# Converting the next sequence's tokens at the end of a step instead of at its beginning, in a transformer kernel that is one hand-ordered pipeline

## Chip, cores, metric

One core of one Trainium2 chip runs the kernel. The metric is the device time of one execution in microseconds (us). The engines are named as in the profile: PE (TensorE, matmuls), PEld (its weight loads), ACT (ScalarE), DVE (VectorE), POOL (GpSimd) and SP (SyncE, which here only issues transfers).

## What is computed

The input is 8 sequences of 512 tokens with 128 features, in fp32. Stage 1 is a layer norm and a causal attention with 16 heads of 8. Stage 2, where the change lies, starts from another layer norm and runs six layers of local attention and feed-forward:

```python
for i in range(DEPTH):                                   # DEPTH = 6
    x = attn_layer(shift_tokens(x), Wqkv[i], q_scale[i], k_scale[i], Wo[i]) + x
    x = ffn_layer(shift_tokens(x), ln_g[i], ln_b[i], W1[i], b1[i], W2[i], b2[i]) + x
```

`shift_tokens` moves half of the features by one token. `attn_layer` projects to q, k and v (16 heads of 64), normalises q and k, applies a rotary embedding with scales, and lets each window of 32 tokens attend to itself and to the window before.

## The kernel before, in words

Everything stays in SBUF between the layers. Each engine has its own instruction stream, in the order in which the code writes it, and the streams meet at semaphores.

In a layer of stage 2 each sequence is worked in `STEPS` = 8 steps. Step p takes one quad of heads (of four) and one half of the 512 tokens. The steps are a software pipeline: in one step, PE projects q and k of the newest item (L1209 to L1211) and v (L1179 to L1181), the item before it (`LAG_MIX`) gets its rotary sums and its squared norms, the one before that its normalised q and k (`LAG_NORM`, L779), the third its scores and exponentials (`LAG_SCORE`), the fourth its transposed probabilities and the product with v (`LAG_VALUE`), the fifth the output projection (`LAG_WO`). The order in a step is:

- PE: scores (L1152, L1162), transposes of half 0 (L1142), v (L1179 to L1181), the sums of squares over the heads (L1195, which waits for POOL's `sqadd_done`), transposes of half 1 (L1142, `transposes(1)`), the projections, probabilities by v (L1230), output projection (L1242).
- ACT: copy of the transposes of half 0 (L886), four exponentials (L895), copy of v (L918), copy of the transposes of half 1 (L886), four exponentials, `Square` of the fresh projections (L931), `Ln` and `Exp` that make the inverse norm (L937, L940), copy of y (L948).
- DVE: row minima of the scores for both halves (L1016), normalised q and k (L779, from two SBUF tensors), a floor under the norms (L1052), two reciprocals of the softmax sums (L1023, `rden`), and the two rotary products, which read the projections in PSUM (L1070, L1075).
- POOL: sum of the squares (L819, `sqadd`), two rotary sums (L797, `rotate`), and the two normalisations of probabilities (L806, `normalise`).

The projections take their tokens as two parts that add up to fp32: `xs_high` (ACT, `tokens_high`, L903, a rounded copy of 128x544 values) and `xs_rest` (POOL, `tokens_rest`, L810, the raw tokens minus `xs_high`). Both are double buffered by sequence. Those of sequence s + 1 are made while sequence s is worked, in step `XS_STEP` = 3, and PE waits for `xs_rest` in step 0 of sequence s + 1 (L1173). SP loads the raw tokens after step 0 of sequence s, and overwrites them after step 0 of s + 1, behind a wait for `xs_rest` (L718).

The first sequence of each layer fills the pipeline: its step 3 has the first scores and step 4 the first transposes. At the other end of the pipeline the layer goes over into the feed-forward part.

Of the kernel before, what the change touches and what calls it, by code (L numbers as in the profile page):

```python
# [26 lines left out]
NSEQ, SEQ, DIM = 8, 512, 128  # L27
# [555 lines left out]
XS_STEP = 3  # L583
# [5 lines left out]
def build_stage2(nc, d, res_sb, u_sb, out, depth):  # L589

    with ExitStack() as st:
# [78 lines left out]
        def steps(l, body):  # L670

            for s in range(NSEQ):
                for p in range(STEPS):
                    body(l, s, p, s == 0)
            for p in range(WO_STEP + 1):
                body(l, NSEQ, p, False)

        def live(s, p, lag, first):

            if first:  # L680
                return p >= lag
            return p < lag if s == NSEQ else True

        def step_no(l, s, p):
            return l * (NSEQ * STEPS) + s * STEPS + p

        def place(p, lag):

            m = (p - lag) % STEPS
            return m // 2, m % 2, m % 2  # L690
# [90 lines left out]
        @block.gpsimd  # L781
        def _(pool):
            pool.memset(xs_raw[:, WIN:WIN + 1], 0.0).then_inc(S["zeroed"], 1)
            pool.memset(xf[:, 0:1], 0.0).then_inc(S["zeroed"], 1)
            pool.memset(qk[:, :, :, :, 0:WIN].rearrange("p a i c t -> p (a i c) t"), 0.0).then_inc(S["zeroed"], 1)
            pool.memset(mean_w[:, :], 1.0 / DIM).then_inc(S["consts"], 1)
            pool.memset(eps[:, :], EPS).then_inc(S["consts"], 1)
            pool.memset(ln_shift[:, :], 0.5 * float(np.log(LN_SCALE))).then_inc(S["consts"], 1)
            pool.wait_ge(S["consts"], 3)

            def step(l, s, p, first):
                n = step_no(l, s, p)

                def rotate(half):

                    par = place(p, LAG_MIX)[2]
                    nc.gpsimd.tensor_tensor(rotated[:, par, :, half, :], rotated[:, par, :, half, :],  # L797
                                            by_sin[:, :, 1 - half, :], (ALU.subtract, ALU.add)[half])\
                      .then_inc(S["add_done"], 1)

                def normalise(h):
                    m, par = n - LAG_SCORE, place(p, LAG_SCORE)[2]
                    pool.wait_ge(S["rden_done"], 2 * m + (h + 1))
                    part = probs[:, par, h, :, :]
                    by = rden[:, par, h, :].unsqueeze(2).to_broadcast([P, NB, KEYS])
                    nc.gpsimd.tensor_tensor(part, part, by, ALU.mult).then_inc(S["probs_done"], 1)  # L806

                def tokens_rest(of):
                    pool.wait_ge(S["xs_high"], l * NSEQ + of + 1)
                    nc.gpsimd.tensor_tensor(xs_rest[:, of % 2, :], xs_raw[:, :], xs_high[:, of % 2, :].bitcast(F32),  # L810
                                            ALU.subtract).then_inc(S["xs_rest"], 1)

                if first and p == 0:
                    tokens_rest(0)
                if live(s, p, LAG_MIX, first):

                    m = n - LAG_MIX
                    pool.wait_ge(S["sq_done"], m + 1)
                    nc.gpsimd.tensor_tensor(sq[:, :, 0, :], sq[:, :, 0, :], sq[:, :, 1, :], ALU.add)\  # L819
                      .then_inc(S["sqadd_done"], 1)  # L820
                    pool.wait_ge(S["prod_done"], 2 * m + 2)
                    rotate(0)
                    rotate(1)
                if p == XS_STEP and s < NSEQ - 1:
                    tokens_rest(s + 1)
                if live(s, p, LAG_SCORE, first):
                    normalise(0)
                    normalise(1)

            def tables(l):  # L830

                pool.wait_ge(S["attn_w"], l * (16 * N_ATTN_DMA) + 16 * N_ATTN_DMA)
                for half in (1, 0):
                    for i in range(2):
                        by = qk_scale[:, 2 * i + half:2 * i + half + 1].to_broadcast([P, SEQ])
                        for t in (rot_cos, rot_sin):
                            nc.gpsimd.tensor_tensor(t[:, i, half, :], t[:, i, 0, :], by, ALU.mult)\
                              .then_inc(S["tables"], 1)
                    if half:
                        pool.wait_ge(S["tables"], l * 8 + 4)  # L840


            tables(0)
            if depth > 1:
                with pool.Fori(0, depth - 1) as l:
                    steps(l, step)
                    tables(l + 1)

                    nc.gpsimd.tensor_copy(in_rows(w_high[:, :]), w_raw).then_inc(S["w_high"], 1)
                    pool.wait_ge(S["w_high"], l + 2)  # L850

                    pool.wait_ge(S["f_xa"], l * NSEQ + NSEQ)
                    nc.gpsimd.tensor_tensor(in_rows(w_rest[:, :]), w_raw, in_rows(w_high[:, :].bitcast(F32)), ALU.subtract)\
                      .then_inc(S["w_rest"], 1)
            steps(depth - 1, step)

        @block.scalar
        def _(act):
# [13 lines left out]
            def step(l, s, p, first):  # L872
# [28 lines left out]
                def tokens_high(of):  # L901
                    act.wait_ge(S["xs_in"], (l * NSEQ + of) * 64 + 64)
                    nc.scalar.activation(xs_high[:, of % 2, :], xs_raw[:, :], ACT.Copy).then_inc(S["xs_high"], 1)  # L903

                if first and p == 0:
                    tokens_high(0)
                if p == XS_STEP and s < NSEQ - 1:
                    tokens_high(s + 1)
                if ln and p == LN_STEP + 2:
                    inverse_std(f)  # L910
                if live(s, p, LAG_VALUE, first):
# [30 lines left out]
                if live(s, p, LAG_VALUE, first):  # L942
                    m = n - LAG_VALUE
                    act.wait_ge(S["pv_done"], m + 1)

                    if not (first and p < LAG_VALUE + 2):
                        act.wait_ge(S["wo_done"], m - 1)
                    nc.scalar.activation(y[:, place(p, LAG_VALUE)[2], :, :],  # L948
                                         vy_bank[:, :].rearrange("p (a t) -> p a t", a=2), ACT.Copy)\
                      .then_inc(S["y_done"], 1)  # L950

            def ffn_gate(f):
                for c, (_, m) in enumerate(CHUNKS):
                    act.wait_ge(S["f_up"], f * NC + (c + 1))
                    nc.scalar.activation(gate[c][0:m, :], up_bank[c][1][0:m, :], ACT.Gelu,
                                         bias=vec[0:m, 2 + NC + c:3 + NC + c]).then_inc(S["f_gate"], 1)
# [19 lines left out]
        def _(dve):  # L976
# [23 lines left out]
            def ffn_hidden(f, par):  # L1000

                for c, (_, m) in enumerate(CHUNKS):
                    dve.wait_ge(S["f_gate"], f * NC + (c + 1))
                    nc.vector.scalar_tensor_tensor(hid[par][c][0:m, :], up_bank[c][0][0:m, :], vec[0:m, 2 + c:3 + c],
                                                   gate[c][0:m, :], ALU.add, ALU.mult).then_inc(S["f_hid"], 1)

            def step(l, s, p, first):
# [54 lines left out]
                if full:  # L1062
                    _, half, par = place(p, 0)
                    toks = slice(half * TOKS, (half + 1) * TOKS)

                    dve.wait_ge(S["sq_done"], n + 1)

                    if not (first and p < 2):
                        dve.wait_ge(S["norm_done"], n - 1)
                    nc.vector.tensor_tensor(rotated[:, par, :, :, :], proj_ps[:, :, :, :], rot_cos[:, :, :, toks],  # L1070
                                            ALU.mult).then_inc(S["prod_done"], 1)

                    if not (first and p == 0):
                        dve.wait_ge(S["add_done"], 2 * n)
                    nc.vector.tensor_tensor(by_sin[:, :, :, :], proj_ps[:, :, :, :], rot_sin[:, :, :, toks],  # L1075
                                            ALU.mult).then_inc(S["prod_done"], 1)
# [327 lines left out]
```

## Time and profile before

| what | value |
|---|---|
| time, median of 3 runs | 4365.89 us |
| lowest and highest run | 4365.57 and 4371.49 us |
| the profiled execution: its time, its span | 4371.49 us, 4369.6 us |
| busy: PE, PEld, DVE, ACT, POOL | 94%, 73%, 69%, 77%, 68% of the span |
| mean granted PE clock | 0.988 of full speed |
| L903 on ACT (48 of them) | 0.645 us each |
| L810 on POOL (48 of them) | 1.338 us each |

The profiled execution is the slowest of the three, 5.6 us above the median. The span runs from the first to the last instruction. Busy shares are means over a whole execution; what a delay costs is read where the delay falls. In a timeline row the first number is the start from the beginning of the span, the second the length, both in us; a bracket at the end is the idle time before it and what ended it. On ACT, DVE and POOL one instruction may be recorded as starting a little before the one ahead of it ends.

### The profile page before, as it was taken

Reading aid. Unit: us, or ns where it says so; the run is one execution under the profiler, and the core shown is the slowest. Engines: PE = TensorE matmul, PEld = TensorE weight load, DVE = VectorE, ACT = ScalarE, POOL = GpSimd, SP = SyncE. Lnnn points to the kernel's source line nnn. Section 1 sums busy time; section 2 is a strip of 40 time slices with the busy share of each in tenths; the row PEclk is TensorE's granted clock in tenths of the full one; section 3 lists DMA queues with packets and bytes.
Section 4 is the critical chain, followed back from the end, with each engine's and each line's share of the span. In section 5 each row is a group of like instructions: output and inputs, shape, how many; then the busy total and the mean of one; then the engine's idle time right before and its main releaser. Section 6 shows DMA issues by size and latency. Waiting matters only on the chain.

```text
span 4369.6 us, 144659 instructions
## 1 busy us (share of the span) xinstructions
PE 4120.8 (94%) x55776; PEld 3186.0 (73%) x55776; DVE 3020.2 (69%) x4910; ACT 3367.6 (77%) x10760; POOL 2986.9 (68%) x2582
## 2 busy tenths in 40 slices
PE   6888886999999999999999999999899999999998
PEld 3555554888857888758888578888488886688884
DVE  6778774777746777657777567777377775677773
ACT  5787885888857888748888568888488887588883
POOL 4667675777737777647777467777387775577771
PEclk9999998999999999999999999999999999999999
DMA  1000002111111111011111111111111111111110
GB/s 33 1 2 1 1 2 60 34 36 35 31 43 40 34 33 38 23 54 35 36 33 33 45 34 36 35 33 29 50 33 35 33 33 51 30 33 35 36 31 24
DMA packets 87730, 139.46 MB, mean 32 GB/s; under 512 B 26224, under 2 KB 33648, under 8 KB 86768
## 3 DMA queue, kind: packets, MB, share of 16 engines
q1 hardware_dynamic: 87024, 129.85, 12.0%
q8 instruction: 467, 7.65, 0.8%
q14 instruction: 239, 1.96, 0.2%
HBM read 26.26 MB, written 2.10 MB: 6 GB/s over the span
## 4 chain that ended last, share of the span: by engine, by line
PE 74%; issue 6%; POOL 2%; ACT 1%; DVE 1%; DMA 0%; SPq 0%; POOLq 0%; ACTq 0%; DVEq 0%
PE s_bank L1162 13%; PE s_bank L1230 10%; PE s_bank L1242 9%; PE s_bank L1142 9%; PE s_bank L1195 7%; PE s_proj L1209 4%; PE s_proj L1210 4%; PE s_proj L1211 4%; PE s_bank L1152 3%; PE s_bank L1179 2%; PE s_bank L1181 2%; PE s_bank L1128 2%; PE s_bank L1180 2%; PE s_bank L1272 1%; PE s_proj L1128 1%
## 5 line engine op out<-in xcount | busy, mean ns | idle before, releaser
L797 POOL TENSOR_TENSOR s_rotated<-s_rotated,s_by_sin 128x512 f32<-128x512 f32 x768 | 1258.7, 1660 | 344.3 <-DVE s_by_sin L1075 344.3
L895 ACT ACTIVATE s_probs<-s_bank,s_neg_max 128x96 f32<-128x96 f32 x3072 | 997.9, 345 | 9.3 <-DVE s_neg_max L1016 9.1
L806 POOL TENSOR_TENSOR s_probs<-s_probs,s_rden 128x384 f32<-128x384 f32 x768 | 658.0, 861 | 408.7 <-DVE s_rden L1023 407.7
L886 ACT ACTIVATE s_probs_t<-s_bank 96x512 f32<-96x512 f32 x768 | 459.6, 598 | 457.9 <-PE s_bank L1142 457.9
L1070 DVE TENSOR_TENSOR s_rotated<-s_proj,s_cos 128x1024 f32<-128x1024 f32 x384 | 470.3, 1225 | 306.0 <-ACT s_sq L931 306.0
L895 ACT ACTIVATION_READ_ACCUMULATOR s_probs<-s_bank,s_neg_max 128x1 f32 x3072 | 653.7, 213 | 0.0
L779 DVE TENSOR_TENSOR s_qk<-s_rotated,s_inv_norm 128x1024 f32<-128x1024 f32 x384 | 636.2, 1657 | 0.0
L1162 PEld LDWEIGHTS s_bank<-s_qk 32*64 32x64 f32 x24576 | 524.9, 132 | 123.1 <-issue 123.1
L1162 PE MATMUL s_bank<-s_qk 32*64 32x96 f32 x24576 | 597.3, 245 | 0.0
L211 POOL TENSOR_TENSOR s_probs<-s_probs,s_rden 128x384 f32<-128x384 f32 (+3 forms) x512 | 407.0, 803 | 203.9 <-DVE s_rden L404 200.1
L819 POOL TENSOR_TENSOR s_sq<-s_sq 128x512 f32<-128x512 f32 x384 | 491.5, 1280 | 40.7 <-ACT s_sq L931 40.7
L1142 PE MATMUL s_bank<-s_ident,s_probs 128*96 128x128 f32 x3072 | 478.1, 278 | 15.0 <-ACT s_probs_t L886 15.0
L1023 DVE RECIPROCAL s_rden<-s_den 128x4 f32<-128x4 f32 x768 | 131.0, 171 | 521.7 <-ACT s_probs L895 521.7
L1230 PE MATMUL s_bank<-s_probs_t,s_v 96*64 96x64 f32 x12288 | 446.1, 226 | 27.0 <-ACT s_probs_t L886 24.5
L1209 PE MATMUL s_proj<-s_xs_high,s_w_high 128*128 128x256 f32 x1536 | 468.8, 305 | 0.0
L1075 DVE TENSOR_TENSOR s_by_sin<-s_proj,s_sin 128x1024 f32<-128x1024 f32 x384 | 466.5, 1215 | 0.0
L1230 PEld LDWEIGHTS s_bank<-s_probs_t,s_v 96*64 96x64 f32 x12288 | 395.6, 139 | 83.1 <-ACT s_probs_t L886 21.5
L931 ACT ACTIVATE s_sq<-s_proj 128x1024 f32<-128x1024 f32 x384 | 402.4, 1048 | 49.2 <-PE s_proj L1211 49.2
L1242 PE MATMUL s_bank<-s_y,s_wo 128*128 128x256 f32 x1536 | 440.3, 410 | 0.0
L1016 DVE TENSOR_REDUCE s_neg_max<-s_bank 128x4 f32<-128x384 f32 x768 | 391.4, 552 | 69.2 <-PE s_bank L1162 66.9
L1210 PE MATMUL s_proj<-s_xs_rest,s_w_high 128*128 128x256 f32 x1536 | 436.3, 284 | 0.0
L1211 PE MATMUL s_proj<-s_xs_high,s_w_rest 128*128 128x256 f32 x1536 | 433.2, 282 | 0.0
(116 smaller groups left out, 8361.0 us busy)
## 6 DMA issues: line engine op xcount, KB each, us to landing
s_v<-s_v SPq DMA_DIRECT2D x384, 128.0 KB, 2.2
s_v<-s_v SPq DMA_DIRECT2D x384, 64.0 KB, 2.0
s_qk<-f_wqk SPq DMA_DIRECT2D x6, 1024.0 KB, 5.6
s_xs_raw<-u SPq DMA_DIRECT2D x48, 128.0 KB, 2.5
s_xf<-u SPq DMA_DIRECT2D x48, 128.0 KB, 2.2
s_xs_raw<-u SPq DMA_DIRECT2D x48, 127.8 KB, 2.5
s_xf<-u SPq DMA_DIRECT2D x48, 127.8 KB, 2.4
s_qk<-f_wv SPq DMA_DIRECT2D x6, 512.0 KB, 6.2
```

The costliest lines, as they stand in the source:

```text
L779: return nc.vector.tensor_tensor(qk[:, quad % 2, :, :, at:at + TOKS], rotated[:, par, :, :, :], by, ALU.mult)
L797: nc.gpsimd.tensor_tensor(rotated[:, par, :, half, :], rotated[:, par, :, half, :], by_sin[:, :, 1 - half, :], (ALU.subtract, ALU.add)[half])\
L806: nc.gpsimd.tensor_tensor(part, part, by, ALU.mult).then_inc(S["probs_done"], 1)
L819: nc.gpsimd.tensor_tensor(sq[:, :, 0, :], sq[:, :, 0, :], sq[:, :, 1, :], ALU.add)\
L895: last = nc.scalar.activation(probs[:, par, h, b, :], score_bank[h][:, b * KEYS:(b + 1) * KEYS], ACT.Exp, scale=-1.0, bias=neg_max[:, par, ...
L1142: last = nc.tensor.transpose(tr_bank[0:KEYS, b * P:(b + 1) * P], probs[:, par, h, b, :], ident[:, :])
L1162: last = nc.tensor.matmul(score_bank[h][HD * i:HD * (i + 1), b * KEYS:(b + 1) * KEYS], qk[rows, quad % 2, 0, c, WIN + at:WIN + at + BLK], ...
L1209: nc.tensor.matmul(proj_ps[:, i, c, :], w[0], xs_high[:, s % 2, at:at + TOKS], start=True, stop=False)
L1210: nc.tensor.matmul(proj_ps[:, i, c, :], w[0], xs_rest[:, s % 2, at:at + TOKS], start=False, stop=False)
L1211: last = nc.tensor.matmul(proj_ps[:, i, c, :], w[1], xs_high[:, s % 2, at:at + TOKS], start=False, stop=True)
L1230: last = nc.tensor.matmul(vy_bank[HD * h:HD * (h + 1), to:to + BLK], v[0:KEYS, cols, half * NB + b, at:at + HD], probs_t[0:KEYS, pair, b, ...
L1242: last = nc.tensor.matmul(wo_bank[:, half * TOKS:(half + 1) * TOKS], wo[:, 2 * quad + pair, :], y[:, par, pair, :], start=(p == LAG_WO and ...
```

## The change

`tokens_rest(s + 1)` moves from between POOL's rotary sums and its normalisations to behind the normalisations of the same step. `tokens_high(s + 1)` moves from the beginning of ACT's step to its end. Both stay in step 3. The calls for the first sequence of a layer (`tokens_high(0)`, `tokens_rest(0)`) stay. So 7 x 6 = 42 of the 48 pairs are moved. No instruction is added or removed, and no wait is written anew: POOL's wait for `xs_high` (L809) and ACT's for the raw tokens (L902) move along.

```diff
@@ POOL, step @@
                     rotate(0)
                     rotate(1)
-                if p == XS_STEP and s < NSEQ - 1:
-                    tokens_rest(s + 1)
                 if live(s, p, LAG_SCORE, first):
                     normalise(0)
                     normalise(1)
+                if p == XS_STEP and s < NSEQ - 1:
+                    tokens_rest(s + 1)
@@ ACT, step @@
                 if first and p == 0:
                     tokens_high(0)
-                if p == XS_STEP and s < NSEQ - 1:
-                    tokens_high(s + 1)
                 if ln and p == LN_STEP + 2:
                     inverse_std(f)
@@ ACT, end of step @@
                                          vy_bank[:, :].rearrange("p (a t) -> p a t", a=2), ACT.Copy)\
                       .then_inc(S["y_done"], 1)
+                if p == XS_STEP and s < NSEQ - 1:
+                    tokens_high(s + 1)
```

## Rows read from the trace of the kernel before

**Rows 1.** The page: span, busy shares, granted clock in 40 slices

```profile
span 4369.6 us, 144659 instructions
...
PE 4120.8 (94%) x55776; PEld 3186.0 (73%) x55776; DVE 3020.2 (69%) x4910; ACT 3367.6 (77%) x10760; POOL 2986.9 (68%) x2582
...
PEclk9999998999999999999999999999999999999999
```

**Rows 2.** Windows: busy time of each engine over one sequence of layer 0

```profile
1117.40:1183.00 65.60, 65.53 (x1048) 55.44 (x1044) 48.78 (x69) 56.33 (x189) 50.98 (x42) 1.00 0.13 30
```

**Rows 3.** Waits of PE in layer 0, from 732 to 1312 us: us in total, times, longest

```profile
PE s_bank L1195 <- POOL s_sq L819: 0.7, 1, 0.7
```

**Rows 4.** Timeline of PE, step 4 of the same sequence

```profile
1126.26 0.64 PE L1142 MATMUL s_bank<-s_ident,s_probs 128*96 128x128 f32 x4
...
1127.20 0.40 PE L1181 MATMUL s_bank<-s_w_high,s_xs_rest 128*128 128x512 f32 x1
1127.44 1.02 PE L1195 MATMUL s_bank<-s_sq,s_same_head 128*128 128x256 f32 x4
...
1132.40 0.49 PE L1152 MATMUL s_bank<-s_band_b,s_ident_b 128*128 128x384 bf16 x2
```

**Rows 5.** Timeline of ACT, into step 3 and into step 4

```profile
1117.30 0.58 ACT L948 ACTIVATE s_y<-s_bank 128x512 f32<-128x512 f32 x1
1117.78 0.65 ACT L903 ACTIVATE s_xs_high<-s_xs_raw 128x544 fp32r<-128x544 f32 x1
...
1125.25 0.57 ACT L948 ACTIVATE s_y<-s_bank 128x512 f32<-128x512 f32 x1
1127.00 0.59 ACT L886 ACTIVATE s_probs_t<-s_bank 96x512 f32<-96x512 f32 x1 [1.17 <-PE s_bank L1142]
```

**Rows 6.** Timeline of POOL, steps 3 and 4

```profile
1122.06 1.35 POOL L810 TENSOR_TENSOR s_xs_rest<-s_xs_raw,s_xs_high 128x544 fp32r<-128x544 f32 x1
...
1124.93 1.28 POOL L819 TENSOR_TENSOR s_sq<-s_sq 128x512 f32<-128x512 f32 x1
...
1131.40 0.83 POOL L806 TENSOR_TENSOR s_probs<-s_probs,s_rden 128x384 f32<-128x384 f32 x1 [0.56 <-DVE s_rden L1023]
```

**Rows 7.** Timeline of DVE, steps 3 and 4

```profile
1123.20 0.18 DVE L1023 RECIPROCAL s_rden<-s_den 128x4 f32<-128x4 f32 x1 [1.56 <-ACT s_probs L895]
...
1127.32 1.59 DVE L779 TENSOR_TENSOR s_qk<-s_rotated,s_inv_norm 128x1024 f32<-128x1024 f32 x1
```

**Rows 8.** Timelines of POOL and DVE, step 3: two rotary sums and L779

```profile
1118.59 3.52 POOL L797 TENSOR_TENSOR s_rotated<-s_rotated,s_by_sin 128x512 f32<-128x512 f32 x2 [1.02 <-DVE s_by_sin L1075]
...
1119.83 2.28 POOL L797 TENSOR_TENSOR s_rotated<-s_rotated,s_by_sin 128x512 f32<-128x512 f32 x1
...
1119.36 1.58 DVE L779 TENSOR_TENSOR s_qk<-s_rotated,s_inv_norm 128x1024 f32<-128x1024 f32 x1
```

**Rows 9.** Timelines of ACT, DVE and PE, first sequence of layer 1

```profile
1340.52 0.72 ACT L940 ACTIVATE s_inv_norm<-s_inv_norm,s_ln_shift 128x512 f32<-128x512 f32 x1
...
1343.20 2.15 DVE L779 TENSOR_TENSOR s_qk<-s_rotated,s_inv_norm 128x1024 f32<-128x1024 f32 x1
...
1343.09 1.13 PE L1195 MATMUL s_bank<-s_sq,s_same_head 128*128 128x256 f32 x4 [0.66 <-POOL s_sq L819]
```

**Rows 10.** PE after long waits (timeline); then windows, granted clock third from last

```profile
2543.04 1.94 PE L1195 MATMUL s_bank<-s_sq,s_same_head 128*128 128x256 f32 x4 [1.76 <-POOL s_sq L819]
...
1945.64 0.59 PE L1152 MATMUL s_bank<-s_band_b,s_ident_b 128*128 128x384 bf16 x2 [1.92 <-ACT s_probs L895]
...
2554.47 0.48 PE L1152 MATMUL s_bank<-s_band_b,s_ident_b 128*128 128x384 bf16 x2 [2.07 <-ACT s_probs L895]
...
2543.00:2547.00 4.00, 3.96 (x16) 3.59 (x16) 2.76 (x3) 0.39 (x1) 2.90 (x2) 0.57 0.23 53
1329.15:1331.75 2.60, 2.56 (x16) 2.17 (x16) 2.60 (x3) 0.39 (x1) 1.50 (x1) 1.00 0.35 80
1945.60:1949.70 4.10, 4.06 (x71) 3.44 (x72) 3.12 (x5) 2.05 (x3) 4.10 (x5) 0.58 0.17 38
```

## Prediction, made before the change was built or run

> **What bounds the kernel now.** I read the page first [rows 1]: PE is busy 94% of the span, the others 68 to 77%, and the granted clock is full nearly everywhere. A share over the whole span says little about one place, so next come the windows of one sequence of stage 2 [rows 2]: of 65.60 us PE is busy 65.53, ACT 56.33, POOL 50.98, DVE 48.78. In such a sequence PE never stops, and the others have 9 to 17 us of slack in eight steps, one to two per step. Then the waits of PE [rows 3]: for the sum of squares that POOL delivers (L1195 behind L819) PE waits once in all of layer 0, 0.7 us. So PE sets the pace, and the question is whether the moved work makes it wait. That is read from the timelines of the four engines around steps 3 and 4 [rows 4 to 7], as it is there that everything moves. I compared this place in all the layers: 36 of the 42 moved pairs lie in sequences with the pattern shown (start times relative to L903 agree within 0.2 us), 6 in the first sequences of the layers [rows 9].
>
> **What the change leaves alone.** ACT does L903 (0.65 us [rows 5]) at the end of step 3 instead of at its beginning. Both places are gaps in which ACT afterwards waits for PE's transposes: the next copy, L886, waits 1.17 us at the start of step 4 [rows 5], which covers 0.65. So ACT delays nobody there; without this cover it would cost 42 x 0.65 = 27 us. Taking L903 out of the beginning of step 3, and L810 (1.35 us [rows 6]) out from before the normalisations, brings ACT and POOL forward, but PE has no idle time in that step that this could give back: 65.53 of 65.60 us [rows 2]. Gain 0. SP's queue is not passed by anything: its next wait for `xs_rest` comes in step 0 of the next sequence, four steps of about 8 us later, and so does PE's.
>
> **What is late now.** L810 needs L903's result. Before, L903 began at 1117.78, and L810 at 1122.06, long after it: POOL never waited for it here. Now L903 is the last thing of ACT's step. Step by step, in the times of [rows 4 to 8]:
>
> 1. The copy of y runs from 1125.25 to 1125.82 [rows 5]. An instruction on ACT begins 0.10 before the end of its predecessor (1117.30 + 0.58 against 1117.78 [rows 5]), so L903 runs from 1125.72 to 1126.37. A hand-over between engines takes about 0.10 (transposes end at 1126.26 + 0.64 = 1126.90 [rows 4], the copy starts at 1127.00 [rows 5]). L903's result is seen at 1126.47.
> 2. POOL has ended its normalisations by then: the last `rden` comes at 1123.38 [rows 7], plus 0.10 and 0.83 is 1124.31. It would go on with L819, the sum of squares, at 1124.93 [rows 6] or sooner. In the new order it stands in front of L810's wait until 1126.47, and L810 takes until 1127.81 (1.34). Queued behind it on POOL are L819 and the rotary sums; PE waits for L819.
> 3. DVE reaches L779 at 1127.32 [rows 7], while L810 runs. What then happens is seen one step earlier [rows 8]. L779 is recorded at 1119.36, during the first rotary sum (1118.59 plus 1.28), and ends at 1120.94, 1.08 after that sum ended at 1119.87. The second sum, recorded at 1119.83 behind L779, takes 2.28 and ends 1.17 after L779. The two engines take turns here, in order of arrival, and none runs beside the other. So L779 runs from 1127.81 to 1128.89, and L819, which arrives at 1127.77, ends at 1128.89 + 1.17 = 1130.06.
> 4. PE, which has reached L1195 at 1127.44 [rows 4], starts it at 1130.16: a wait of 2.7 us, where it needed L819 by then and had it from 1126.21 (1124.93 + 1.28 [rows 6]). The margin was 1.2, the delay is 3.9.
>
> The Trainium skill (SBUF — State Buffer, section "SBUF: two separate sides") says the same of step 3 as a rule: the port pair that VectorE and GpSimd share is an exclusive lock, held for a whole instruction, against a VectorE operation with two SBUF inputs too. With the lock L819 ends at 1130.06, and without it at 1129.05. The sum by the one is 106 us before clock effects, by the other 70. The trace agrees with the lock, by the 2.28 against 1.28 us [rows 8].
>
> Does the lateness go on? After the wait all of PE's later work moves by 2.7, and what the others do behind it too. POOL ends L819 at 1130.06, both rotary sums (2.5) at 1132.6, one normalisation at 1133.4, and the second one is due at 1131.40 + 2.7 = 1134.1 [rows 6]. So POOL has caught up before step 5, and there is one wait per sequence. It is not absorbed later, since PE has no idle time in the rest of the sequence.
>
> 36 x 2.7 = 97 us.
>
> In the six first sequences there is no copy of y yet. `Exp` ends at 1341.24 [rows 9], so L903 runs from 1341.14 to 1341.79, L810 from 1341.89 to 1343.23. L819 arrives at 1343.19, and L779 at 1343.20 [rows 9]: a tie. If L819 is first it ends at 1344.47 and PE starts at 1344.57 instead of 1343.09, 1.5 us later; if L779 is first, 2.5. I take 1.5: 6 x 1.5 = 9 us; the other bound is 15.
>
> **The clock.** PE at full clock runs at 2.4 GHz, and at the other level at 1.2. After waits of 1.76 and 1.92 us the granted clock was 0.57 and 0.58 over the next 4 us [rows 10]. In the window from 1329.15, which begins with the same L1195, it was 1.00, and after a wait of 2.07 us the two matmuls of L1152 took 0.48, as they do at full clock, where behind the wait of 1.92 us they took 0.59 [rows 4, 10]. So after waits of this size both happen. The new waits are longer than any of these. I take 7 in 10 for the 36, and half for the six, whose waits would be about 0.66 + 1.5 = 2.1. The price is read from the same 16 matmuls of L1195 and the projections at both levels: 4.00 us against 2.60 [rows 10], so 1.4 each. That is 25 x 1.4 + 3 x 1.4 = 39 us, with the bounds 0 and 42 x 1.4 = 59.
>
> The Trainium skill (TensorE: Matmul & The Clock Gate, section "HAM oscillation") tells of a kernel whose clock fell at every one of its waits between bursts; by that the term would be 59 instead of 39. The rows here show both outcomes, so it is a rival below.
>
> **Sum.** 97 + 9 + 39 = 145 us. On the profiled execution that is 4371.5 + 145 = 4516.5; against the median of the runs, 5.6 lower, it is 4365.9 + 145 = 4511.
>
> **Rivals.** A measurement of this kernel tells a difference of over 0.2% (8.7 us) from none.
>
> - The waits come as said and the clock stays up: 4366 + 106 = 4472. For it: the wait of 2.07 us that passed without a fall. Against it: the waits are longer. 1 in 10.
> - The waits come and the clock falls after each: 4366 + 106 + 59 = 4531. For it speaks the length of the waits. Where a fall begins relative to a wait varies, so I hold all 42 for less likely. 13 in 100.
> - No turn-taking at L779 (it gets through before L810, or L819 goes ahead of it): L819 ends at 1127.77 + 1.28 = 1129.05, PE starts at 1129.15, 1.7 late. 36 x 1.7 + 9 = 70, so 4436, and up to 4460 with some falls of the clock. It decides if DVE reaches L779 later than 1127.77, that is 0.45 later than now. 14 in 100.
> - The late POOL makes PE wait a second time, in step 5, because the rotary sums meet other DVE work: another 1.3 us each, 42 x 1.3 = 55, so 4566. Against it: 0.7 us of margin in the walk above. 5 in 100.
> - It doesn't hurt: L810 is early enough, within 0.2%. It would need L810 to end 3.9 - 1.2 = 2.7 us sooner than reckoned, and so L903 to run elsewhere than behind the copy of y. 2 in 100.
> - Faster: in the first sequences PE waits in step 3 and again in step 4 (0.66 us [rows 9]). If those waits hang on POOL's L810, and nothing replaces them, 6 x (1.35 + 0.66) = 12 us come back: 4354. It needs that POOL takes L819 before PE asks for it even in the 36 others, so a wait for L903 of under 1.2 us beyond 1124.93. 1 in 100.
>
> **How the numbers follow.** The forecast (waits of 2.7 us, the clock falling after most) has 55 in 100 and gives 4511, with 4490 to 4525 as its own range. The low end of the range, 4440, takes in the case of a clock that stays up and part of the case without turn-taking; the high end, 4550, the case of a clock that always falls with the 15 instead of the 9 us, and a little of a price above 1.4. Outside lie most of the fourth case and the last three: 2 in 10 at most. Slower has 0.97, no difference 0.02, faster 0.01.
>
> **What would show it.** L903 in step 3 begins 0.1 before the copy of y ends, and L810 begins 0.1 after L903 and is among those that waited for ACT, 42 times. PE's wait at L1195 behind L819 rises from a few to 42 times, with 2.5 us and more of idle time in the 36. L819 in step 4 is recorded with about 2.3 us instead of 1.28 in them, as it stands behind L779. The granted clock falls below the 0.988 of now, by some 30 falls; step 4 takes 10.7 us at full clock and 12 with a fall. Steps 5 to 7 and 0 to 3 keep their lengths. Stage 1 and the feed-forward parts are unchanged. The prediction is wrong if ACT reaches L903 much earlier than 1125.7 because PE and ACT are less bound to each other than I read, if POOL's wait is shorter for that reason, or if the fall of the clock is much rarer or dearer than the rows let me see.

## The result, and the profile after

The changed kernel takes 4478.94 us (median of 4 runs, 4474.06 to 4494.91) against 4365.93 us: a ratio of 1.026, with a 95% interval of 1.023 to 1.029. On another occasion, with five runs, it was 1.0255 (1.0241 to 1.0269). The kernel is 113 us slower; 145 us slower was forecast. The profiled execution of the changed kernel, at 4491.05 us, is 12 us above that median, which the clock explains further below.

The page of the changed kernel (its profiled execution has a span of 4489.2 us, 119.6 more than that of before [rows 1]) has the same work in a longer span, and POOL now has 28% of the chain that ended last (before: 2%):

```profile
span 4489.2 us, 144659 instructions
...
PE 4147.1 (92%) x55776; PEld 3193.3 (71%) x55776; DVE 3025.2 (67%) x4910; ACT 3368.8 (75%) x10760; POOL 2988.9 (67%) x2582
...
PE 37%; POOL 28%; issue 14%; DVE 2%; ACT 2%; POOLq 0%; DMA 0%; SPq 0%; ACTq 0%; DVEq 0%
```

A window over the same sequence as in [rows 2], from step 3 to the next step 3 (68.07 us instead of 65.60, PE busy for the same 65.6). The two windows begin and end at slightly different places of the step; from the first L1152 of step 3 to that of the next step 3 the sequence took 65.56 us before and takes 68.22 now:

```profile
1135.93:1204.00 68.07, 65.57 (x1040) 55.14 (x1033) 48.67 (x69) 56.26 (x189) 50.86 (x42) 1.00 0.13 29
```

Timeline of ACT there, at the end of step 3; it answers to [rows 5]. L903 begins 0.10 before the copy of y ends:

```profile
1144.15 0.58 ACT L946 ACTIVATE s_y<-s_bank 128x512 f32<-128x512 f32 x1
1144.63 0.65 ACT L903 ACTIVATE s_xs_high<-s_xs_raw 128x544 fp32r<-128x544 f32 x1
1145.90 0.59 ACT L886 ACTIVATE s_probs_t<-s_bank 96x512 f32<-96x512 f32 x1 [0.62 <-PE s_bank L1142]
```

Timeline of POOL, then of DVE, which answer to [rows 6, 7]. POOL stands still for 2.17 us in front of L810. L779 arrives at 1146.22, while L810 runs, and L819 arrives behind it and is recorded with 2.24 us instead of 1.28:

```profile
1142.36 0.83 POOL L806 TENSOR_TENSOR s_probs<-s_probs,s_rden 128x384 f32<-128x384 f32 x1 [0.58 <-DVE s_rden L1023]
1145.36 1.35 POOL L810 TENSOR_TENSOR s_xs_rest<-s_xs_raw,s_xs_high 128x544 fp32r<-128x544 f32 x1 [2.17 <-ACT s_xs_high L903]
1146.67 2.24 POOL L819 TENSOR_TENSOR s_sq<-s_sq 128x512 f32<-128x512 f32 x1
1148.87 2.51 POOL L797 TENSOR_TENSOR s_rotated<-s_rotated,s_by_sin 128x512 f32<-128x512 f32 x2
1151.34 0.82 POOL L806 TENSOR_TENSOR s_probs<-s_probs,s_rden 128x384 f32<-128x384 f32 x1
...
1146.22 1.56 DVE L779 TENSOR_TENSOR s_qk<-s_rotated,s_inv_norm 128x1024 f32<-128x1024 f32 x1
```

Timeline of PE, which answers to [rows 4]. L1195 began 0.24 us after L1181 before, and begins 2.85 after it now, with 2.46 us of idle time. So PE is 2.85 - 0.24 = 2.61 us late. From L1195 to L1230 it then takes 2.93 us against 2.92 before, and the whole step 10.68 against 8.04:

```profile
1146.11 0.40 PE L1181 MATMUL s_bank<-s_w_high,s_xs_rest 128*128 128x512 f32 x1
1148.96 1.13 PE L1195 MATMUL s_bank<-s_sq,s_same_head 128*128 128x256 f32 x4 [2.46 <-POOL s_sq L819]
...
1151.89 1.15 PE L1230 MATMUL s_bank<-s_probs_t,s_v 96*64 96x64 f32 x32
...
1153.94 0.49 PE L1152 MATMUL s_bank<-s_band_b,s_ident_b 128*128 128x384 bf16 x2
```

The waits over the whole execution (us, times, longest) say how often; the first row is PE's and answers to [rows 3], the second POOL's:

```profile
PE s_bank L1195 <- POOL s_sq L819: 122.8, 58, 2.5
...
POOL s_xs_rest L810 <- ACT s_xs_high L903: 222.1, 47, 27.4
```

The same PE wait was 25.0 us in 21 cases over the whole execution before. That is 98 us more of waiting.

In the first sequence of layer 1 (timelines of PE, POOL and DVE, which answer to [rows 9]) L819 was at the door at 1367.22, 0.04 before L779 at 1367.26. It went first and kept its 1.26 us, L779 was recorded with 2.31, and PE's idle time rose from 0.66 to 2.04:

```profile
1368.54 1.40 PE L1195 MATMUL s_bank<-s_sq,s_same_head 128*128 128x256 f32 x4 [2.04 <-POOL s_sq L819]
...
1367.22 1.26 POOL L819 TENSOR_TENSOR s_sq<-s_sq 128x512 f32<-128x512 f32 x1
...
1367.26 2.31 DVE L779 TENSOR_TENSOR s_qk<-s_rotated,s_inv_norm 128x1024 f32<-128x1024 f32 x1
```

Last, a step in which the clock fell behind the wait (timeline of PE, then windows with the granted clock third from last, the second without a fall). From the start of L1195 to that of L1230 it takes 4.29 us instead of 2.93 (1148.96 to 1151.89 above), so 1.36 more:

```profile
1707.76 2.08 PE L1195 MATMUL s_bank<-s_sq,s_same_head 128*128 128x256 f32 x4 [2.47 <-POOL s_sq L819]
...
1712.05 0.63 PE L1230 MATMUL s_bank<-s_probs_t,s_v 96*64 96x64 f32 x14
...
1707.70:1711.80 4.10, 4.04 (x19) 3.52 (x20) 0.78 (x2) 1.07 (x5) 3.28 (x4) 0.65 0.20 48
1148.95:1152.00 3.05, 3.04 (x23) 2.73 (x24) 0.78 (x2) 1.43 (x7) 3.05 (x3) 1.00 0.28 65
```

In the 36 later sequences of this execution step 4 takes 10.6 to 10.7 us (before: 7.95 to 8.24), and 12.0 to 12.2 in the 7 in which the clock fell. Without a fall that is 2.65 us more on average. In the 6 first ones it takes 9.3 (before: 7.9), and 10.8 to 10.9 in the 4 with a fall.

### The profile page after: what moved, and what is told of

Same layout as the page of the kernel before. It is cut to its first block, busy times and chain, and to the rows that moved or that the text cites. A ratio compares the mean times of both kernels' runs of the same rounds, so it can differ in the third digit from the quotient of the medians.

```text
span 4489.2 us, 144659 instructions
## 1 busy us (share of the span) xinstructions
PE 4147.1 (92%) x55776; PEld 3193.3 (71%) x55776; DVE 3025.2 (67%) x4910; ACT 3368.8 (75%) x10760; POOL 2988.9 (67%) x2582
## 4 chain that ended last, share of the span: by engine, by line
PE 37%; POOL 28%; issue 14%; DVE 2%; ACT 2%; POOLq 0%; DMA 0%; SPq 0%; ACTq 0%; DVEq 0%
POOL s_rotated L797 14%; POOL s_sq L819 7%; POOL s_probs L806 7%; PE s_bank L1162 6%; PE s_bank L1242 5%; PE s_bank L1230 5%; PE s_bank L1142 4%; PE s_bank L1195 4%; PE s_bank L1128 2%; PE s_proj L1209 2%; PE s_proj L1210 2%; PE s_proj L1211 2%; PE s_bank L1272 1%; PE s_bank L1152 1%; DVE s_qk L779 1%
## 5 line engine op out<-in xcount | busy, mean ns | idle before, releaser
L797 POOL TENSOR_TENSOR s_rotated<-s_rotated,s_by_sin 128x512 f32<-128x512 f32 x768 | 1222.4, 1612 | 341.2 <-DVE s_by_sin L1075 341.2
L779 DVE TENSOR_TENSOR s_qk<-s_rotated,s_inv_norm 128x1024 f32<-128x1024 f32 x384 | 634.9, 1653 | 0.0
L819 POOL TENSOR_TENSOR s_sq<-s_sq 128x512 f32<-128x512 f32 x384 | 526.4, 1371 | 38.9 <-ACT s_sq L929 38.9
L1195 PE MATMUL s_bank<-s_sq,s_same_head 128*128 128x256 f32 x1536 | 407.1, 388 | 122.8 <-POOL s_sq L819 122.8
L1142 PE MATMUL s_bank<-s_ident,s_probs 128*96 128x128 f32 x3072 | 483.9, 281 | 15.0 <-ACT s_probs_t L886 15.0
L1230 PE MATMUL s_bank<-s_probs_t,s_v 96*64 96x64 f32 x12288 | 444.6, 225 | 25.1 <-ACT s_probs_t L886 24.4
L1230 PEld LDWEIGHTS s_bank<-s_probs_t,s_v 96*64 96x64 f32 x12288 | 393.7, 138 | 81.0 <-ACT s_probs_t L886 21.7
```

The lines of the kernel that those rows point to most:

```text
L779: return nc.vector.tensor_tensor(qk[:, quad % 2, :, :, at:at + TOKS], rotated[:, par, :, :, :], by, ALU.mult)
L1142: last = nc.tensor.transpose(tr_bank[0:KEYS, b * P:(b + 1) * P], probs[:, par, h, b, :], ident[:, :])
L1195: last = nc.tensor.matmul(ss_bank[:, i * TOKS:(i + 1) * TOKS], same_head[:, :], sq[:, i, 0, :], start=True, stop=True)
L1230: last = nc.tensor.matmul(vy_bank[HD * h:HD * (h + 1), to:to + BLK], v[0:KEYS, cols, half * NB + b, at:at + HD], probs_t[0:KEYS, pair, b, ...
```

## The experiments

Ratios are to the kernel before, measured beside it on the same chip. Diffs are against the changed kernel where nothing else is said.

### Half of the change at a time

POOL's half alone (against the kernel before):

```diff
-                if p == XS_STEP and s < NSEQ - 1:
-                    tokens_rest(s + 1)
                 if live(s, p, LAG_SCORE, first):
                     normalise(0)
                     normalise(1)
+                if p == XS_STEP and s < NSEQ - 1:
+                    tokens_rest(s + 1)
```

> Only POOL's half of the change: L810 behind the normalisations, L903 at the beginning of ACT's step 3 as before. Theory (L810 is late because L903 is): L903 is ready long before, so L810 starts when the second normalisation ends, about 1124.3 in the times of the kernel before, ends 1125.6, and L819 ends 1126.9, before PE asks at 1127.44. No wait: ratio to before 1.000 (within 0.002). Rival (it is POOL's new order that costs, whatever ACT does): L819 comes 0.7 us later in every sequence and, with L779 in its way, PE waits 0.5 to 1 us, 20 to 40 us in all: ratio 1.005 to 1.010.

Measured: 0.9999 (0.9988 to 1.0011). POOL's new order is free, as long as `xs_high` is there. Timelines of POOL and PE: L819 runs at 1124.63 to 1125.91, and PE takes it at 1126.54 without idling.

```profile
1123.34 1.35 POOL L810 TENSOR_TENSOR s_xs_rest<-s_xs_raw,s_xs_high 128x544 fp32r<-128x544 f32 x1
1124.63 1.28 POOL L819 TENSOR_TENSOR s_sq<-s_sq 128x512 f32<-128x512 f32 x1
...
1126.54 1.02 PE L1195 MATMUL s_bank<-s_sq,s_same_head 128*128 128x256 f32 x4
```

ACT's half alone (against the kernel before, `tokens_high` moves to the end of the step, POOL as it was):

```diff
-                if p == XS_STEP and s < NSEQ - 1:
-                    tokens_high(s + 1)
                 if ln and p == LN_STEP + 2:
                     inverse_std(f)
...
                       .then_inc(S["y_done"], 1)
+                if p == XS_STEP and s < NSEQ - 1:
+                    tokens_high(s + 1)
```

> Only ACT's half: L903 at the end of step 3, L810 ahead of the normalisations as before. Theory: POOL stands from 1122.1 to 1126.5 in front of L810 and has both normalisations and L819 behind it. PE first waits 3.4 us for the transposes of step 4 (L1142 behind L806), then about 0.9 more for L819: 4.3 us x 36, and about 4 us x 6 in the first sequences, 180 us, and up to 60 more if the clock falls after each: ratio 1.041 to 1.055. Rival (ACT's place alone costs nothing, POOL has the slack to take it): ratio under 1.01.

Measured: 1.0546 (1.0528 to 1.0563), twice the slow-down of the whole change. POOL stands still for 4.35 us with both normalisations behind it, and PE waits twice in step 4, first for the probabilities (3.27), then for the sum of squares. Timelines of POOL and PE:

```profile
1163.05 1.33 POOL L810 TENSOR_TENSOR s_xs_rest<-s_xs_raw,s_xs_high 128x544 fp32r<-128x544 f32 x1 [4.35 <-ACT s_xs_high L903]
...
1166.20 0.64 PE L1142 MATMUL s_bank<-s_ident,s_probs 128*96 128x128 f32 x4 [3.27 <-POOL s_probs L806]
1168.21 2.07 PE L1195 MATMUL s_bank<-s_sq,s_same_head 128*128 128x256 f32 x4 [0.68 <-POOL s_sq L819]
```

So the cost hangs on ACT's move, and POOL's move takes half of it back.

### Late `xs_high`, but asked for later

```diff
+                if p == XS_STEP + 1 and s < NSEQ - 1:
+                    tokens_rest(s + 1)
                 if live(s, p, LAG_SCORE, first):
                     normalise(0)
                     normalise(1)
-                if p == XS_STEP and s < NSEQ - 1:
-                    tokens_rest(s + 1)
```

> ACT as in the changed kernel (L903 at the end of step 3), but POOL's L810 one step later, in step 4, between the rotary sums and the normalisations. Theory: L903 is ready by then and L810 stands where there is slack, as it did in step 3 before. No wait of PE: ratio 1.000 (within 0.002). This also says that L903 at the end of ACT's step costs nothing in itself. Rival (L903 there delays ACT's copies L886): ratio 1.003 to 1.006, 0.3 to 0.65 us x 42.

Measured: 1.0002 (0.9989 to 1.0016). L903 at the end of ACT's step costs nothing by itself. What costs is that an engine asks for its result too soon, with other work queued behind.

### Is it lateness, or the turn of L779?

ACT converts the tokens ahead of the copy of y, 0.48 us earlier than in the changed kernel:

```diff
+                if p == XS_STEP and s < NSEQ - 1:
+                    tokens_high(s + 1)
                 if live(s, p, LAG_VALUE, first):
                     m = n - LAG_VALUE
                     act.wait_ge(S["pv_done"], m + 1)
...
                       .then_inc(S["y_done"], 1)
-                if p == XS_STEP and s < NSEQ - 1:
-                    tokens_high(s + 1)
```

> As the changed kernel, but ACT does L903 ahead of the copy of y instead of behind it, 0.48 us earlier. Theory of taking turns: L810 then ends at 1127.2, L819 is at the door at 1127.2, ahead of L779 at 1127.32, so L819 no longer stands behind L779: the wait of PE falls from 2.7 to about 1.1 us, 36 x 1.1 + 6 x 1.4 = 48 us and few falls of the clock, ratio 1.011 to 1.013; L819 in step 4 is recorded with 1.28 us instead of 2.25. Rival (no turns; the wait is just L810's lateness): the wait falls by 0.5 to 2.2 us, 36 x 2.2 + 8 = 87 us, ratio 1.020 to 1.024.

Measured: 1.0135 (1.0118 to 1.0152), just above the 1.011 to 1.013 of taking turns and well under the 1.020 to 1.024 of the rival. L903 comes half a microsecond earlier, and PE's idle time falls from 2.46 to 0.99 us. Timelines of POOL, DVE and PE: L819 arrives at 1137.85, 0.05 before L779 at 1137.90, and goes first; now L779 is the one with 2.30 us.

```profile
1136.55 1.34 POOL L810 TENSOR_TENSOR s_xs_rest<-s_xs_raw,s_xs_high 128x544 fp32r<-128x544 f32 x1 [1.69 <-ACT s_xs_high L903]
1137.85 1.27 POOL L819 TENSOR_TENSOR s_sq<-s_sq 128x512 f32<-128x512 f32 x1
...
1137.90 2.30 DVE L779 TENSOR_TENSOR s_qk<-s_rotated,s_inv_norm 128x1024 f32<-128x1024 f32 x1
...
1139.18 1.13 PE L1195 MATMUL s_bank<-s_sq,s_same_head 128*128 128x256 f32 x4 [0.99 <-POOL s_sq L819]
```

Of the 1.47 us, 0.5 are L903's and 1.0 the turn of L779. The clock fell behind none of the 36 waits of about 1 us. The turn is what the rule quoted in the prediction from the Trainium skill (SBUF — State Buffer, "SBUF: two separate sides") leads one to expect, and here it is separated from mere lateness.

### A longer wait, and the clock

```diff
                 if p == XS_STEP and s < NSEQ - 1:
+                    scratch(s + 1)      # L810's subtraction, into a spare tile
                     tokens_rest(s + 1)
```

> The changed kernel with L810 done twice (once into a spare tile, then as before), to lengthen PE's wait and to see how often the clock falls behind a longer one. By the taking of turns: first copy until 1127.8, L779 until 1128.9, second copy until 1130.0, L819 until 1131.3, so PE waits 3.9 us, 36 x 3.9 + 6 x 3 = 158 us. Theory (falls grow common with the length of the wait: 7 of 36 at 2.45 us of idle time, nearly all at 3.6): 36 falls or more at 1.4 us, 50 us: ratio 1.046 to 1.052. Rival (falls stay as rare as in the changed kernel, 11 of 42): 158 + 16 us, ratio 1.039 to 1.041.

Measured: 1.0538 (1.0521 to 1.0554). Neither number was right. The idle time is 3.7 us, where 3.6 was reckoned (4.3 in the first sequences), and the clock fell in 41 of the 42 steps, as the theory had it. But in 34 of the 41 the fall was dearer: from L1201 to L1236, the lines that are L1195 and L1230 elsewhere, it takes 5.29 us in the one shown against 2.93, so 2.36 instead of 1.4, and the granted clock is 0.50 through the whole of a 4 us window (timeline of PE, then windows). In the other 7 it takes 4.2 to 4.5 us, so the fall costs 1.3 to 1.6:

```profile
1025.04 2.07 PE L1201 MATMUL s_bank<-s_sq,s_same_head 128*128 128x256 f32 x4 [3.74 <-POOL s_sq L824]
...
1030.33 1.15 PE L1236 MATMUL s_bank<-s_probs_t,s_v 96*64 96x64 f32 x32
...
1025.00:1029.00 4.00, 3.96 (x14) 3.41 (x15) 0.78 (x2) 1.00 (x4) 3.26 (x3) 0.50 0.03 7
```

### The changed kernel again

> The changed kernel once more, for a closer ratio and to see what its scatter goes with. Theory: the scatter of 4474 to 4495 us is the number of falls of the clock, so that the time goes with the granted clock at half a microsecond for each microsecond at half clock; ratio 1.023 to 1.029. Rival: it goes with something else, and runs of equal clock differ by over 5 us.

Measured: 1.0255 (1.0241 to 1.0269), 4477.52 to 4483.60 us. The fastest run has the highest mean clock, 0.988, and the two slowest have 0.986 and 0.985, but the spread of 6 us is too small to say more: the clock is given to 0.001, which is 4.5 us here.

The wider scatter of the four earlier runs and their profiled execution is a better test. The clock is either full or half, so a mean of 0.988 means 2.4% of the time at half clock, and if half of that time is lost, 1.2% of the span (an estimate; for 4477.52 us: 4475.7 x 0.012 = 54). Taken off in this way, the five earlier executions, 4474 to 4495 us at clocks of 0.989 to 0.984, leave 4416 to 4425 us. The slowest, 4494.91 us at 0.984, leaves 4423 and is no exception. The scatter of 21 us shrinks to 8, so most of it goes with the clock.

The five new runs leave 4416.3 to 4423.8 us (median 4420.9), and the 15 runs of the kernel before 4312.9 to 4324.2 (median 4319.1). With the clock taken off, the change costs 4420.9 - 4319.1 = 102 us, an estimate that is good to a few us.

In the profiled execution of this run 8 of the 42 steps had a fall: 5 of the 6 first sequences, and 3 of the 36 others. One of these three was dearer than any in the first execution of the changed kernel, though the wait was the same: from L1195 to L1230 it takes 5.42 us against 2.93, so 2.49 (timeline of PE, then windows):

```profile
4277.39 2.08 PE L1195 MATMUL s_bank<-s_sq,s_same_head 128*128 128x256 f32 x4 [2.45 <-POOL s_sq L819]
...
4282.81 0.91 PE L1230 MATMUL s_bank<-s_probs_t,s_v 96*64 96x64 f32 x12
...
4277.35:4281.35 4.00, 3.96 (x14) 3.43 (x15) 0.78 (x2) 0.99 (x4) 3.27 (x3) 0.50 0.21 49
```

### An attempt to gain

The order of the kernel before, but in the first sequence of each layer both conversions in step 4 (against the kernel before, on both engines):

```diff
-                if p == XS_STEP and s < NSEQ - 1:
+                if p == XS_STEP + (1 if first else 0) and s < NSEQ - 1:
```

> The order of the kernel before, but in the first sequence of each layer L903 and L810 come one step later, in step 4, so that L819 no longer stands behind L810 in the step where PE waited 0.66 us for it. Theory: 6 x 0.6 = 4 us gained, ratio 0.999, at the edge of what can be told. Rival (the wait moves to step 5 with L810): 1.000.

Measured: 0.9993 (0.9984 to 1.0002), so no difference that can be told. In four of the six layers (in the other two the clock fell at this place) steps 4 and 5 together take 7.46 + 8.40 = 15.86 us there, against 7.92 + 8.02 = 15.94 before. The 0.66 us in front of L1195 are gone from step 4, but PE now waits 0.41 us in the same step for the copy of the transposes, and step 5 is 0.38 us longer: L1179 begins 0.65 us after L1142 there, instead of 0.39. Timeline of PE, first sequence of layer 1:

```profile
1343.46 1.15 PE L1230 MATMUL s_bank<-s_probs_t,s_v 96*64 96x64 f32 x32 [0.41 <-ACT s_probs_t L886]
...
1346.45 0.64 PE L1142 MATMUL s_bank<-s_ident,s_probs 128*96 128x128 f32 x4
1347.10 0.51 PE L1179 MATMUL s_bank<-s_w_high,s_xs_high 128*128 128x512 f32 x1
```

No version here beats the kernel before.

## Why the prediction was right, and where it was off

- **The direction and the mechanism held.** L903 follows the copy of y by the 0.10 overlap, L810 waits for it, L779 takes its turn before L819, PE waits at L1195. Each of these is in the timelines above, and the two halves of the change apart show that ACT's move is the cause.
- **36 x 2.7 = 97 us for the later sequences.** Measured 2.65 and 2.66 each on average in the two profiled executions, 96 us. PE takes the sum of squares 0.05 us after L819 ends (1148.91 and 1148.96), where 0.10 was reckoned, and L779's part, put at 1.08, is 1.07 by [rows 8] (1120.94 - 1119.87). The turn of L779 was given as the difference between 106 and 70 us, and moving L903 by half a microsecond shows it separately.
- **6 x 1.5 = 9 us for the first sequences.** The steps without a fall are 9.3 - 7.9 = 1.4 us longer: 8 us. The tie fell as assumed, L819 first by 0.04 us. That was luck: the walk had the two 0.01 us apart, far less than it could resolve, and the other order would have been 15 us.
- **One wait per sequence, none after it.** Right: POOL's second rotary sum and normalisation are back in place in step 4, and steps 5 to 2 kept their lengths: 8.8 us in steps 5 and 6, 7.95 in the others. Without falls the step lengths make the change cost 96 + 8 = 104 us, and the runs with the clock taken off 102, against 106.
- **The clock, 39 us: this term was too large.** The step that failed is "7 in 10 for the 36": 7 of 36 fell in the profiled execution, and 3 of 36 in the second one. "Half for the six" was 4 and 5 of 6. The price, 1.4, was about right: 1.4 for the later and 1.5 for the first sequences, and 2.5 for one fall of the second execution. So the term was 16 us in the first execution, and 104 + 16 = 120 us is what its span grew by (119.6). In the medians of the runs it is about 113 - 102 = 11. Of the miss of 145 - 113 = 32 us, 28 are this term and 4 the two others. The few waits of 1.8 to 2.1 us in the trace before could not carry a share for waits of 2.5, and longer was taken for likelier. What separates the falls among equal waits was not tried and stays open.
- **The rivals.** The case without a fall (4472) was nearest to the result, which lies between it and the forecast. No turn-taking (4436), a second wait (4566), no effect and a gain are all excluded by the timelines. The announced sign of some 30 falls did not come.
- **ACT's cover.** L903's 0.65 us are hidden in the wait for PE's transposes, now 0.62 us instead of 1.17, and with L810 asked for later the kernel is as fast as before.

## What to carry to other kernels

When an operation moves to the end of one engine's step, look at who takes its result and what is queued behind that taker: here ACT lost nothing, and POOL's sum of squares, which needs neither token tile, made PE wait. A step that is late may also lose its turn to an instruction that had been behind it, so that half a microsecond can decide over one and a half. And price a fall of the clock apart from the wait, with a wide range for how often it comes: the wait could be reckoned to 0.1 us, the falls only by counting them.

## What the runs showed of the hardware that was not expected

- The same wait in the same place brought a fall of PE's clock in some steps and not in others. Over the profiled executions of the changed kernel and its repetition it was 10 of 72 after 2.3 to 2.5 us in the later sequences, and 9 of 12 after 2.04 us in the first ones. With the longer wait it was 35 of 36 after 3.7 us, and with the shorter one 0 of 36 after about 1 us.
- So the single wait doesn't decide alone. The first sequences differ in that PE has also stood idle at the start of the same step, for 1.7 to 2.1 us (timeline of PE, changed kernel, layer 1). That may be why falls are more common there, but no run tests it.

```profile
1363.25 0.48 PE L1152 MATMUL s_bank<-s_band_b,s_ident_b 128*128 128x384 bf16 x2 [2.08 <-ACT s_probs L895]
```

- Nor is each fall equally dear. From L1195 to L1230 it costs 1.36 us after a wait of 2.46 in one step and 2.49 after one of 2.45 in another. After 3.7 to 4.3 us the dearer kind was the common one, 34 of 41.
- The turns at SBUF between POOL and DVE went to the one that came first, by as little as 0.04 to 0.05 us: L819 before L779 or behind it is a difference of 1.0 us for the one that comes second.
